# A transformer block with two attentions: dense products split in halves over neighbouring beats

## The edit

A plan word can now end in a step: `20:q1.0/1 21:q1.0` does one unit of q1.0 in beat 20 and the rest in beat 21, where the result is handed on. A unit is one matmul over a chunk of features for q, k and f, one token tile of the bank for v and p, and one of the eight matmuls of m. The earlier item `ma` (first four matmuls of m) becomes `m.0/4`. Between the steps of one product no other dense item may stand. Units wait only for what they read: a chunk of features, or the pair of gelu blocks. The plans of the usual slots are written anew; the other slots keep theirs.

```diff
 PLAN = {
-    "X": """7:dq2.1< 7:dk2.1< 31:dq1.0 43:dk1.0 1:L1 2:ma.3 4:m.3 8:v2.0 9:v2.1 11:t1.0 12:ta2.0 13:ta2.1 14:t1.1 15:p2.0
-            17:p2.1 18:R2 19:q1.0 22:q1.1 24:k1.0 26:k1.1 26:t2.0 27:t2.1 31:f.0 33:u.0 33:f.1 35:u.1
-            35:f.2 36:G.0 38:y.0 38:u.2 38:f.3 39:R3 41:u.3 41:f.4 42:G.1 43:u.4 43:f.5 44:y.1 46:u.5
-            46:f.6 46:G.2""",
-    "Y": """7:dq1.1 7:dk1.1 31:dk2.0 43:dq2.0 0:u.6 0:y.2 0:f.7 0:dR 2:u.7 3:G.3 5:y.3 4:R1 8:v1.0 8:v1.1 11:tc.0 12:ta1.0
-            14:tc.1 14:ta1.1 16:p1.0 17:p1.1 20:k2.0 21:k2.1 22:ma.0 24:m.0 26:tx.0 27:tx.1 29:q2.0
-            32:q2.1 35:ma.1 37:m.1 43:ma.2 45:m.2""",
+    "X": """7:dq2.1< 7:dk2.1< 31:dq1.0 43:dk1.0 0:m.3/2 1:L1 1:m.3/2 2:m.3/2 3:m.3 8:v2.0/1 9:v2.0 11:ta2.0 11:v2.1/1 12:v2.1
+            12:ta2.1 13:t1.0 13:t1.1 14:p2.0/1 15:p2.0 17:p2.1/1 18:p2.1 19:R2 20:q1.0/1 21:q1.0 22:q1.1/1 23:q1.1
+            24:k1.0/1 25:k1.0 26:k1.1/1 27:k1.1 29:t2.0 30:t2.1 32:f.0/1 33:f.0 35:u.0 35:f.1/1 36:f.1 38:u.1 38:f.2/1
+            39:G.0 39:f.2 39:R3 41:y.0 41:u.2 41:f.3/1 42:f.3 44:u.3 44:f.4/1 45:G.1 45:f.4 47:y.1 47:u.4""",
+    "Y": """7:dq1.1 7:dk1.1 31:dk2.0 43:dq2.0 0:dR 0:f.5/1 1:f.5 2:f.6/1 3:u.5 3:f.6 4:G.2 4:R1 5:u.6 5:f.7/1 6:y.2 6:f.7 8:u.7
+            8:v1.0/1 9:G.3 9:v1.0 11:y.3 11:ta1.0 11:v1.1/1 12:v1.1 12:ta1.1 13:tc.0 13:tc.1 14:p1.0/1 15:p1.0 17:p1.1/1
+            18:p1.1 20:k2.0/1 21:k2.0 22:k2.1/1 23:k2.1 24:m.0/2 25:m.0/2 26:m.0/2 27:m.0 29:tx.0 30:tx.1 32:q2.0/1
+            33:q2.0 35:q2.1/1 36:q2.1 38:m.1/2 39:m.1/2 41:m.1/2 42:m.1 43:m.2/2 44:m.2/3 45:m.2""",
 }
...
-            def by_feature(dst, w, at, src):
+            def by_feature(dst, w, at, src, some, ready, before):
 
-                for c in range(HC):
+                for c in some:
+                    pe.wait_ge(ready, before + c + 1)
                     last = pe.matmul(dst, w[:, c, at:at + P], src[:, c, :], start=(c == 0), stop=(c == HC - 1))
                 return last
...
-                    if name == "ma":
-
-                        bank = claim()
-                        pe.wait_ge(gelu_ready, b * PAIRS + PAIRS // 2)
-                        by_token(dense[:, bank, 0:H], inner, mlp_w, 0, part, range(FC // 2), FC)
+                    name, step, units = name.partition("/")
                     if not is_dense(name):
                         continue
-                    bank = (BEFORE[like] + k) % 2 if name == "m" else claim()
-                    recent.append(item)
-                    k += 1
+
+                    bank = (BEFORE[like] + k) % 2 if begun else claim()
                     d = dense[:, bank, :]
+                    at_unit = begun.pop((name, part), 0)
+                    assert not begun
+                    if step:
+                        begun[name, part] = at_unit + int(units)
+                        some = range(at_unit, at_unit + int(units))
+                    else:
+                        some = range(at_unit, FC if name == "m" else 2)
+                        recent.append(item)
+                        k += 1
...
-                        pe.wait_ge(gelu_ready, (b + 1) * PAIRS)
-                        last = by_token(d[:, 0:H], inner, mlp_w, 0, part, range(FC // 2, FC), FC)
-                    last.then_inc(dense_made, 1)
+                        pe.wait_ge(gelu_ready, b * PAIRS + some[-1] // 2 + 1)
+                        last = by_token(d[:, 0:H], inner, mlp_w, 0, part, some, FC)
+                    if not step:
+                        last.then_inc(dense_made, 1)
```

More of the change, by code:

```diff
@@ L112 @@
             22:q2.1< 23:dq2.0< 23:dq2.1< 25:k1.0 27:k1.1 31:dk1.0 34:q1.0 36:q1.1 43:dq1.0""",
-    ("X", NB - 1): """7:dq2.1< 7:dk2.1< 31:dk2.0 2:ma.3 4:m.3 8:v2.0 9:v2.1 12:ta2.0 13:ta2.1 15:p2.0 17:p2.1 18:R2 20:tc.0 21:tc.1
+    ("X", NB - 1): """7:dq2.1< 7:dk2.1< 31:dk2.0 2:m.3/4 4:m.3 8:v2.0 9:v2.1 12:ta2.0 13:ta2.1 15:p2.0 17:p2.1 18:R2 20:tc.0 21:tc.1
             23:k2.0 25:k2.1 26:t2.0 27:t2.1 31:f.0 33:u.0 33:f.1 35:u.1 35:f.2 36:G.0 38:y.0 38:u.2 38:f.3 39:R3
@@ L117 @@
     ("Y", NB - 1): """8:dk2.1 0:u.6 0:y.2 0:f.7 0:dR 2:u.7 3:G.3 5:y.3 4:R1 8:v2.0> 9:v2.1> 12:ta1.0 13:ta1.1 14:p1.0 15:p1.1 18:tx.0
-            19:tx.1 21:q2.0 22:q2.1 23:dq2.0 23:dq2.1 26:ma.0 28:m.0 35:ma.1 37:m.1 38:ma.2 40:m.2""",
-    ("X", NB): "0:ma.3 0:m.3",
+            19:tx.1 21:q2.0 22:q2.1 23:dq2.0 23:dq2.1 26:m.0/4 28:m.0 35:m.1/4 37:m.1 38:m.2/4 40:m.2""",
+    ("X", NB): "0:m.3/4 0:m.3",
     ("Y", NB): """12:ta2.0 13:ta2.1 15:p2.0 17:p2.1 18:R2 24:t2.0 25:t2.1 28:f.0 30:u.0 30:f.1 32:u.1
@@ L122 @@
             45:u.6 45:y.2 45:f.7""",
-    ("X", NB + 1): """0:u.7< 0:G.3< 1:y.3< 3:ma.0< 3:m.0< 5:ma.1< 5:m.1< 8:ma.2< 8:m.2< 9:ma.3 9:m.3 12:ta2.0 12:ta2.1
+    ("X", NB + 1): """0:u.7< 0:G.3< 1:y.3< 3:m.0/4< 3:m.0< 5:m.1/4< 5:m.1< 8:m.2/4< 8:m.2< 9:m.3/4 9:m.3 12:ta2.0 12:ta2.1
             12:p2.0 12:p2.1 12:t2.0 12:t2.1 12:f.0 12:f.1 12:u.0 12:u.1 12:f.2 12:G.0
@@ L126 @@
             12:y.2 12:u.6 12:f.7 12:u.7""",
-    ("Y", NB + 1): """0:G.3 0:y.3 0:ma.0 0:m.0 0:ma.1 0:m.1 0:ma.2 0:m.2 0:ma.3 2:m.3""",
+    ("Y", NB + 1): """0:G.3 0:y.3 0:m.0/4 0:m.0 0:m.1/4 0:m.1 0:m.2/4 0:m.2 0:m.3/4 2:m.3""",
 }
@@ L145, in planned @@
             name, _, part = name.rstrip("<>").partition(".")
+            part, step, units = part.partition("/")
             off += OFFSET[name]
-            if name in ("ma", "m") and part == "3" and slot == "X":
+            if name == "m" and part == "3" and slot == "X":
                 off -= 1
             if 0 <= like + off < NB:
-                beats[int(beat)].append((name, int(part or 0), like + off, i + off))
+                beats[int(beat)].append((name + step + units, int(part or 0), like + off, i + off))
     return beats
@@ L215, in is_dense @@
 def is_dense(name):
-    return name not in ("M", "S", "PV", "R1", "R2", "R3", "L1", "u", "G", "y", "ma", "dR", "dq1", "dk1", "dq2", "dk2")
+    return "/" not in name and name not in ("M", "S", "PV", "R1", "R2", "R3", "L1", "u", "G", "y", "dR", "dq1", "dk1",
+                                            "dq2", "dk2")
 STARTED, BEFORE, _count = {}, {}, {}
@@ L566, in by_token @@
                 return last
+            begun = {}
             def body(like, i):
@@ L672, in body @@
                     elif name in ("q1", "k1"):
-                        pe.wait_ge(turned["t1"], (b + 1) * HC)
-                        last = by_feature(d, qkv_w, (name == "k1") * H + part * P, feat_a)
+                        last = by_feature(d, qkv_w, (name == "k1") * H + part * P, feat_a, some, turned["t1"], b * HC)
                     elif name == "q2":
-                        pe.wait_ge(turned["tx"], (b + 1) * HC)
-                        last = by_feature(d, q2_w, part * P, feat_b)
+                        last = by_feature(d, q2_w, part * P, feat_b, some, turned["tx"], b * HC)
                     elif name == "k2":
-                        pe.wait_ge(turned["tc"], (b + 1) * HC)
-                        last = by_feature(d, kv2_w, part * P, feat_a)
+                        last = by_feature(d, kv2_w, part * P, feat_a, some, turned["tc"], b * HC)
                     elif name in ("v1", "v2"):
@@ L683, in body @@
                         w, c0 = (qkv_w, 2 * H) if name == "v1" else (kv2_w, H)
-                        for t in range(2):
+                        for t in some:
                             last = by_token(d[:, t * H:(t + 1) * H], feat_a, w, c0, 2 * part + t)
                     elif name in ("p1", "p2"):
-                        if name == "p2" and part == 0 and blike == 0:
+                        if name == "p2" and part == 0 and at_unit == 0 and blike == 0:
                             pe.wait_ge(late_loaded, 3 * 16)
                         pe.wait_ge(turned["ta1" if name == "p1" else "ta2"], (b + 1) * HC)
-                        for t in range(2):
+                        for t in some:
                             last = by_token(d[:, t * H:(t + 1) * H], feat_b,
@@ L693, in body @@
                     elif name == "f":
-                        pe.wait_ge(turned["t2"], (b + 1) * HC)
-                        last = by_feature(d, fc_w, part * P, feat_b)
-                    else:
-                        pe.wait_ge(gelu_ready, (b + 1) * PAIRS)
-                        last = by_token(d[:, 0:H], inner, mlp_w, 0, part, range(FC // 2, FC), FC)
-                    last.then_inc(dense_made, 1)
+                        last = by_feature(d, fc_w, part * P, feat_b, some, turned["t2"], b * HC)
+                    else:
+                        pe.wait_ge(gelu_ready, b * PAIRS + some[-1] // 2 + 1)
+                        last = by_token(d[:, 0:H], inner, mlp_w, 0, part, some, FC)
+                    if not step:
+                        last.then_inc(dense_made, 1)
                 if like == FIRST:
```

## The computation

```python
x = layer_norm(hidden, ln1_g, ln1_b)
q, k, v = split(x @ c_attn_w + c_attn_b)
hidden = hidden + merge(attn(q, k, v, causal)) @ attn_proj_w + attn_proj_b
x = layer_norm(hidden, lnx_g, lnx_b)
q = x @ q_attn_w + q_attn_b
k, v = split(encoder @ x_kv_w + x_kv_b)
hidden = hidden + merge(attn(q, k, v, logits, tril k=2)) @ x_proj_w + x_proj_b
x = layer_norm(hidden, ln2_g, ln2_b)
hidden = hidden + gelu_tanh(x @ fc_w + fc_b) @ mlp_proj_w + mlp_proj_b
```

## The kernel as it stood

| what | us |
| --- | --- |
| time, median of three (lowest to highest) | 1188.54 (1183.14 to 1189.95) |
| span of the profiled execution | 1181.9 |
| TensorE matmul busy (share of the span) | 1050.8 (89%) |
| TensorE weight load | 631.7 (53%) |
| VectorE | 795.3 (67%) |
| ScalarE | 605.6 (51%) |
| GpSimd | 447.1 (38%) |

### Profiler output for the unedited kernel

How to read it: one execution, slowest core, us unless ns; L and a number is a source line. 1 busy time by engine, 2 the same in 40 slices (tenths; PEclk the granted TensorE clock), 3 DMA queues, 4 the chain that set the end, 5 groups by cost and what they waited for, 6 DMA issues and landing times.

```text
span 1181.9 us, 20170 instructions
## 1 busy us (share of the span) xinstructions
PE 1050.8 (89%) x7104; PEld 631.7 (53%) x7104; DVE 795.3 (67%) x1898; ACT 605.6 (51%) x1154; POOL 447.1 (38%) x818
## 2 busy tenths in 40 slices
PE   5677889898899999998899999999899997898877
PEld 2244545464566545674466645674466644564545
DVE  3557657877866877667867777767876777565223
ACT  1135445556654575446654565545654574456422
POOL 5213434535443523435344533435342424224120
PEclk9778989999999999999999999999999999999989
DMA  6893376372344536262254536263253411400000
GB/s 179 102 147 67 90 124 95 54 99 31 60 63 70 72 56 91 38 92 46 53 71 69 73 50 97 38 87 51 47 77 64 61 54 37 60 15 2 9 9 18
DMA packets 58007, 77.28 MB, mean 65 GB/s; under 512 B 11813, under 2 KB 32373, under 8 KB 57846
## 3 DMA queue, kind: packets, MB, share of 16 engines
q1 hardware_dynamic: 57908, 76.00, 41.0%
HBM read 17.45 MB, written 4.19 MB: 18 GB/s over the span
## 4 chain that ended last, share of the span: by engine, by line
PE 61%; DVE 13%; ACT 10%; issue 5%; DMA 5%; SPq 3%; POOL 2%; DVEq 0%; POOLq 0%; ACTq 0%
PE dense L564 17%; PE dense L558 14%; PE pv_out L638 11%; PE scores L624 8%; DVE row_max L842 5%; PE max_scores L604 5%; PE dense L552 3%; DMA k_stack<-parts_k 3%; PE max_scores L607 3%; SPq L523 2%; ACT probs L731 2%; ACT inner L757 2%; DVE rest_k L875 1%; ACT parts_q L753 1%; DVE max_parts L851 1%
## 5 line engine op out<-in xcount | busy, mean ns | idle before, releaser
L731 ACT ACTIVATE probs<-scores 128x512 f32<-128x512 f32 (+3 forms) x768 | 381.0, 530 | 313.9 <-PE scores L624 310.0
L842 DVE TENSOR_REDUCE row_max<-max_scores 128x1 f32<-128x512 f32 (+6 forms) x1024 | 443.9, 481 | 125.3 <-PE max_scores L607 123.6
L1010 POOL TENSOR_SCALAR_AFFINE_SELECT probs<-probs 128x256 f32<-128x256 f32 x512 | 217.9, 444 | 487.1 <-ACT probs L731 486.0
L624 PE MATMUL scores<-q_stack,k_stack 101*128 101x512 bf16 (+6 forms) x1024 | 269.5, 305 | 32.5 <-ACT probs L731 23.2
L604 PE MATMUL max_scores<-k_stack,q_stack 99*128 99x384 bf16 (+5 forms) x768 | 215.3, 281 | 21.8 <-DVE row_max L842 15.4
L607 PE MATMUL max_scores<-k_stack,q_stack 127*128 127x128 bf16 (+2 forms) x1024 | 185.8, 222 | 0.0
L638 PE MATMUL pv_out<-probs,v_ones 128*32 128x512 f32 (+6 forms) x2048 | 167.2, 444 | 0.0
L564 PE MATMUL dense<-mlp_w,inner 128*128 128x256 f32 x512 | 124.0, 389 | 10.0 <-DVE rest_k L875 4.5
L624 PEld LDWEIGHTS scores<-q_stack,k_stack 101*128 101x128 bf16 x1024 | 89.2, 98 | 79.4 <-ACT probs L731 44.4
L607 PEld LDWEIGHTS max_scores<-k_stack,q_stack 127*128 127x128 bf16 x1024 | 92.4, 100 | 69.5 <-issue 37.1
L604 PEld LDWEIGHTS max_scores<-k_stack,q_stack 99*128 99x128 bf16 x768 | 75.9, 99 | 96.7 <-issue 46.3
(11 more groups left out here) (86 smaller groups left out, 1202.3 us busy)
## 6 DMA issues: line engine op xcount, KB each, us to landing
q_stack<-parts_q SPq DMA_DIRECT2D x192, 128.0 KB
k_stack<-parts_k SPq DMA_DIRECT2D x192, 128.0 KB, 6.3
x_in<-in_x SPq DMA_DIRECT2D x8, 512.0 KB, 8.7
x_in<-in_ctx SPq DMA_DIRECT2D x8, 512.0 KB, 9.2
hidden<-in_x SPq DMA_DIRECT2D x8, 512.0 KB, 6.2
out_y<-hidden SPq DMA_DIRECT2D x32, 128.0 KB, 1.7
k_stack<-inner SPq DMA_DIRECT2D x6, 208.0 KB
q_stack<-max_rows SPq DMA_DIRECT2D x64, 8.0 KB
```

The costliest lines, as they stand in the source:

```text
L624: last = pe.matmul(scores[:, part % EXP_BANKS, c0:c0 + w], keys[0:KALL, head, kb * P:(kb + 1) * P], queries[0:KALL, head, q0:T], start=Tru ...
L731: nc.scalar.activation(probs[:, head % (2 * GH), c0:c0 + w], scores[:, part % EXP_BANKS, 0:w], ACT.Exp, scale=SCALE).then_inc(exp_done, 1)
L842: last = nc.vector.tensor_reduce(row_max[:, g % 2, c:c + 1], max_scores[:, part % MAX_BANKS, c0:c0 + W[q]], AX.X, ALU.max)
L1010: nc.gpsimd.affine_select(out=v, in_=v, compare_op=ALU.is_ge, fill=0.0, base=q0 - kb * P + LAST[at.kind], pattern=[[0, 2], [1, P]], channe ...
```

## Expected

TensorE was taken to set the pace in the steady stretch, idle 6.3%, so only its idle time could be won: 1188.5 - 23 + 4 = about 1170 us, range 1145 to 1193.

## Measured

The kernel needs nearly the same time, 0.24% less.

The new kernel takes 1184.03 us (median of 20 runs, 1178.44 to 1187.24) against 1184.91 us (20 runs, 1183.04 to 1189.95) for the kernel before. The ratio on record is 0.9976, 95% interval 0.9964 to 0.9987: faster by a quarter of a per cent, where 1.6% was forecast. (The medians alone lie 0.9 us apart, the means 2.4 us.) The kernel before was known from three runs when the forecast was made, with a median of 1188.54 us; over 20 runs it takes 3.6 us less.

A forecast was written before the change was run, and what follows sets the result against it.

The forecast's parts named there:

- 23 us of TensorE's idle time won: In 11 usual attention slots, about 730 us, TensorE idles 6.3%, 46 us; half, 23 us, was expected back.
- 4 us lost to transposes that come a beat earlier: ta1 and ta2, directly behind the last group's normalisation, wait about 0.4 us more in each of 11 slots: 4 us.
- bursts: Claimed cause of idle time: v1's halves in one beat hold TensorE about 3.8 us; ScalarE lacks a score tile 3.62 us.
- The second missing term: With half a product moved to the next beat, a dense bank has longer to be read before reuse; no separate size.
- A reading that was off: In the dense products, a 512-column product was taken as two matmuls of 611 ns mean, before and after the change.
- The other side: Idle time is fixed-order latency; earlier ta, later f, u, y add 0.5 us each usual slot: 1200 us; slower 0.16.

The follow-up runs named there:

- the best version: The mixed kernel (0.9722) with q1.0 and k2.0 whole in beat 20, a beat earlier, against the kernel before: 1146.92 us, ratio 0.9678.

## Looking back

### Why the prediction was wrong

The prediction was 1170 us: 1188.5 us less 23 us of TensorE's idle time won, plus 4 us lost to transposes that come a beat earlier. 1184.03 us was measured, a ratio of 0.9976 (0.9964 to 0.9987) to the kernel before, which takes 1184.91 us over 20 runs. The starting point of the sum was thus 3.6 us too high; against the right one the forecast would have been about 1166 us, and further off.

**The main cause.** The change wins about what was forecast and pays it back at once, in new waits of TensorE for VectorE. In the two traces TensorE's waits for score banks, maximum banks and the maxima's transpose fell from 46.3 to 26.0 us. Its wait for attn_out rose from 2.9 to 18.3 us, and its waits for VectorE to read q and k products out of a bank from 19.1 to 23.3 us. The largest part lies in beats 7 to 18, where v, the transposes and the projections stand. With v, the transposes (t and ta) and the first p put back whole and in their old order there, and the last gelu steps of a Y slot moved behind them, the new plan took 1159.0 us, 0.9772 of the kernel before.

**The gain.** "I expect half of it back, 23 us", of 46 us of idle time: the waits for the attention's banks fell by 20.3 us, so the size was right. But the reason was only partly right. It was put down to the halves. With the q, k, v, p and f products of the new plan whole, in the beat of their second half, the kernel took 1178.45 us (0.9942), a little less than with halves. With halves in the old places it took 1190.91 us (1.0045), much of that from a lower clock: its profile has four stretches of 3.4 us at half the full clock in the usual slots, the kernel before none. The best evidence is a mixed plan: the new places, the old order in beats 7 to 18, the last gelu steps late. With all those products whole (m still in quarters) it took 1155.68 us (0.9744), so 2.6% came without any halved product. That it is the distance from the beats with PV which counts was not tried apart from the even spacing. Halves paid in one place only: with q1.0, k1, f.0 to f.3 and the second p products halved, the mixed plan went to 0.9722 (the intervals overlap), and two stretches of each X slot from 33.4 to 32.0 us.

One part of the gain had nothing to do with bursts. The transpose of the maxima waited 6.2 us in the usual slots of the kernel before and not at all in those of the new one. VectorE makes the maxima by a cast that took 1.93 us while GpSimd added in the same 2 us, and the new plan has an f product for TensorE in that time.

**The step that was mis-sized.** "About 0.4 us more in each of 11 slots gives back 4 us" for the transposes of attn_out in beat 11. In the kernel before, that one move alone, with nothing halved, made it 1198.38 us (1.0113), 13.4 us or 1.2 us a slot: over three times the term. The row showed a wait of 0.18 us because a whole beat and another transpose lay between the last normalisation and this one. That was the slack, and the sum counted on the wait as it was with the slack.

**The first missing term.** The gelu steps u.7, y.2, G.3 and y.3 went to beats 6 to 11 of Y, and the sum had no term for them. VectorE has y.2 (1.21 us) and u.7 (0.67 us) in its list ahead of attn_out and worked from 448.78 us to attn_out at 453.64 us with no idle time, while TensorE waited 1.90 us. Moving the four steps behind, and nothing else, took the wait to 0.91 us and the kernel to 1175.38 us (0.9923).

**The second missing term, with the wrong sign.** "A dense bank has longer to be read before its second use." A halved product claims its bank with its first half, a beat before the whole product would, and fills it only with its second. The first halves of k2.1, q2.1 and q1.1 waited 0.98, 0.63 and 0.98 us for VectorE. Making these three products whole, alone, gave 1176.42 us (0.993). Giving VectorE one more beat, in the best version, removed the waits of 0.64 us that whole products still had, and the kernel took 1146.92 us (0.9678).

**The clock.** Not foreseen. After two of the four new waits of 2.26 us, TensorE ran at its half clock for 3.4 us (shown in the last section). Beats 7 to 18 of Y take 20.5 and 20.4 us there, and 18.6 to 18.9 us in the other slots of the steady stretch.

**A reading that was off.** The prediction has a product of 512 columns as two matmuls of 611 ns. The profile shows four such records for one product, which overlap and take 1.9 us together. The sum does not use it.

**The other side.** The stated way to a slower kernel, new waits of 0.5 us a slot from the earlier ta and the moved gelu steps, named the right places. It was given as the alternative to a gain. In fact both happened and cancelled. That the time came out almost unchanged is no sign of a small effect.

Left open: how the 20.3 us won divide among the moved f products, q2.0 and the moved v. The gain in X's beats 19 to 42 was not taken apart product by product. Nor was it tried to move gelu steps in the old plan.

### What to carry to other kernels

Where engines follow one fixed list in order, judge a move by the slack it removes and not by the wait the profile shows now: 0.18 us of wait stood where a move by one beat cost 1.2 us. Moving a producer, or splitting it so that it ends a step later, asks three things: when it claims its buffer, when its reader can start, and what else stands in the reader's list ahead of what the next product needs. When a rewritten schedule yields nothing, cut the period into stretches and compare them one by one. Here a null result of 0.2% held parts from both plans that together give 3.2%.

### What the runs showed of the hardware

The granted clock fell inside the steady stretch, where the kernel before kept it at 1.00. Windows of the new kernel, before and during (columns as in the windows above; the clock is the third figure from the end):

```profile
318.00:320.40 2.40, 0.14 (x3) 0.04 (x1) 2.37 (x7) 1.75 (x3) 0.88 (x3) 0.96 0.31 96
320.40:324.00 3.60, 3.60 (x13) 2.83 (x14) 1.86 (x4) 0.59 (x2) 0.28 (x1) 0.55 1.08 124
```

TensorE did 0.14 us of work in 2.40 us, and then worked at about half the full clock, so at 1.2 GHz instead of 2.4, for most of 3.6 us. Four transposes took 1.09 us there and 0.63 us at 454.21 us, at full clock, after a wait of 1.90 us. From 324.00 us on the clock is 1.00 again. The 2.26 us waits at 320 and 586 us came with the low clock, the 2.26 us waits at 720.94 and 853.55 us and the 1.90 us wait did not. With the new plan's products whole, all five waits of 1.84 us were followed by it (453.20 to 456.60 us at 0.50), and with halves in the old places two of five waits of 1.66 us. So the length of the one wait does not decide it. The profile of the new kernel shows two such drops between 250 and 970 us in its run, which was the fastest of 20. The eight of the 20 runs with a mean granted clock of 0.967 or less took 1184.0 us or more, the other twelve 1178.4 to 1185.2 us. That fits more drops in them, but their traces were not seen.

The Trainium skill, TensorE: Matmul & The Clock Gate, section "HAM oscillation — how this bites in real kernels", describes waits that put the clock back to half, so that the work behind them starts slow. The trace agrees for two of the four waits of 2.26 us (0.55 of full clock behind the one at 320 us). The section speaks of waits for DMA. Here it was a wait for VectorE.

VectorE's cast of the maxima (128x16) takes 0.17 us in most cases and 1.31 to 1.93 us in the twelve of 64 cases of the kernel before in which GpSimd's addition of 128x1024 (2.35 us) runs at the same time. In all twelve it ends 0.03 to 0.04 us behind that addition.

Busy time of TensorE said little of the change: 1050.8 us before, 1046.8 us in the new kernel, 1039.8 us in the mixed kernel at 0.9722 of the time. Its idle time in the usual slots said it: 42.0, 42.3 and 18.7 us. The Trainium skill, Perfetto Trace Analysis, section "Identifying the Most-Contended Engine", warns that matmul busy time is not a good measure of how near TensorE is to its limit. No run here tests that limit.
